# Graph network on one core: edge counts formed by halves of a group, with earlier and larger second-layer fills and no repeated matmuls

**Profile.** One profiled execution on the slowest core, in us unless ns is written; L12 is line 12 of the kernel. 1 busy time (PEld: TensorE's weight loads), 2 busy tenths in 40 slices (PEclk: granted clock), 3 DMA queues, 4 the chain that ended last, 5 costly groups with the idle time before them and its releaser, 6 DMA issues.

```text
span 568.1 us, 15671 instructions
## 1 busy us (share of the span) xinstructions
PE 473.3 (83%) x4912; PEld 384.3 (68%) x4912; DVE 443.3 (78%) x1717; ACT 327.1 (58%) x817; POOL 395.0 (70%) x423
## 2 busy tenths in 40 slices
PE   1387899888788888899878899889889889999894
PEld 0355677666576676687766677767667778777794
DVE  4499899898688768779778778887788886898462
ACT  1076677676466656556656556656566555665353
POOL 6777777777777777777777777777777777776000
PEclk9999999999698979888999888989999979999898
DMA  7623333333323333223333323333232332322022
GB/s 247 165 70 85 88 96 85 91 95 78 92 76 86 84 81 84 80 78 89 87 86 80 90 78 81 86 82 88 78 95 74 87 87 71 96 79 63 1 59 58
DMA packets 74341, 49.07 MB, mean 86 GB/s; under 512 B 53474, under 2 KB 67229, under 8 KB 74125
## 3 DMA queue, kind: packets, MB, share of 16 engines
q0 software_dynamic: 13312, 27.23, 17.1%
q1 hardware_dynamic: 60941, 20.77, 14.8%
HBM read 36.12 MB, written 1.60 MB: 66 GB/s over the span
## 4 chain that ended last, share of the span: by engine, by line
POOL 60%; issue 21%; PE 11%; DVE 3%; ACT 2%; DMA 1%; SPq 1%; POOLq 0%; DVEq 0%; ACTq 0%
POOL work L835 47%; POOL AT L835 13%; PE ps L870 7%; PE ps L927 1%; ACT AT L1083 1%; PE ps L943 1%; SPq L828 1%; PE ps L649 1%; DMA work<-in_x,idx 1%; DVE work L1019 1%; PE ps L914 0%; ACT rT L641 0%; PE ps L631 0%; DVE work L1053 0%; DVE work L1009 0%
## 5 line engine op out<-in xcount | busy, mean ns | idle before, releaser
L835 POOL DMA_INDIRECT work<-in_x,idx x336 | 318.4, 948 | 103.7 <-issue 101.5
L1083 ACT CAST AT<-ps 128x350 f32 x416 | 196.8, 473 | 69.4 <-ACT AT L1083 32.9
L943 PE MATMUL ps<-work 128*128 128x350 f16 x584 | 145.2, 325 | 21.4 <-ACT AT L1083 12.8
L1019 DVE TENSOR_SCALAR work<-ps,work 128x350 f16<-128x350 f16 x416 | 136.7, 393 | 1.1 <-issue 1.1
L870 PE MATMUL ps<-AT 128*128 128x128 bf16 (+1 forms) x1575 | 118.0, 229 | 0.4 <-DVE AT L722 0.4
L870 PEld LDWEIGHTS ps<-AT 128*128 128x128 f16 (+1 forms) x1575 | 101.1, 103 | 3.4 <-DVE AT L722 0.6
L914 PE MATMUL ps<-wc,work 99*128 99x128 bf16 x872 | 72.1, 232 | 31.8 <-DVE work L1053 15.1
L927 PE MATMUL ps<-work 128*128 128x39 f32 x672 | 92.1, 287 | 7.3 <-issue 5.9
L927 PEld LDWEIGHTS ps<-work 128*128 128x128 f32 x672 | 84.7, 198 | 18.2 <-issue 14.6
L1053 DVE TENSOR_TENSOR work<-ps,work 128x512 f32<-128x512 f32 x83 | 57.2, 689 | 49.2 <-DMA work<-in_x,idx 46.4
L835 POOL DMA_INDIRECT AT<-in_x,idx x80 | 75.5, 944 | 24.4 <-issue 24.1
(11 more groups left out here) (122 smaller groups left out, 432.3 us busy)
## 6 DMA issues: line engine op xcount, KB each, us to landing
work<-work SPq DMA_DIRECT2D x312, 32.0 KB
work<-in_x,idx POOLq DMA_INDIRECT x336, 2.4
work<-in_efT SPq DMA_DIRECT2D x52, 64.0 KB
hT<-in_xT SPq DMA_DIRECT2D x1, 1600.0 KB, 10.3
xb<-in_x SPq DMA_DIRECT2D x25, 64.0 KB
out<-work SPq DMA_DIRECT2D x6, 256.0 KB
AT<-in_x,idx POOLq DMA_INDIRECT x80
AT<-in_rows SPq DMA_DIRECT2D x1, 512.0 KB, 3.9
```

Source lines behind the costliest of these rows:

```text
L835: pool.indirect_dma_start(gathered_tile(u, j)[0:n, :], None, x, bass.IndirectOffsetOnAxis(idx[0:n, t:t + 1], 0))\
L943: mm = nc.tensor.matmul(psA[j % 2], own[j], mv[:, u % 2, j, :], start=True, stop=False, skip_group_check=True)
L1019: nc.vector.tensor_scalar(mv[:, k, j, :], iota_ps[:, 0:CCOLS], m_key[:, t:t + 1], None, ALU.is_equal).then_inc(mv_done, 1)
L1083: nc.scalar.copy(AT[:, :, bass.ds(base[j], CWIN)], psA[j % 2].rearrange("p (a w) -> p a w", w=CWIN)).then_inc(copied, 1)
```

**Old kernel.**

| | before |
|---|---|
| median of 3 runs | 571.32 us (570.45 to 571.83) |
| profiled execution, time / span | 569.88 us / 568.1 us |
| mean granted TensorE clock | 0.939 |
| PE / PEld busy | 473.3 us (83%) / 384.3 us (68%) |
| DVE busy | 443.3 us (78%) |
| ACT busy | 327.1 us (58%) |
| POOL busy | 395.0 us (70%) |

**Computes.**

```python
x = LN(x + GIN(x, edge_attr, src, dst))          # layer 1
x = LN(x + CONV(x, src, dst))                    # layer 2; 3125 nodes x 128, 53125 edges sorted by dst

GIN:  e = (edge_feat @ We1 + be1) @ We2 + be2
      msg = relu(e + node_feat[src])
      pooled = segment_sum(msg, dst)
      h = (1 + eps) * node_feat + pooled
      h = relu(bn1(h @ Wm1 + bm1)) @ Wm2 + bm2 ;  return bn2(h)
CONV: out1 = x @ W1.T + b1
      aggr = segment_sum(x[src], dst)
      return out1 + aggr @ W2.T + b2
```

**Patch.** The unit in which counts are formed becomes a half group of two tiles. A slot does two halves; in 20 slots (every fourth from 8 to 84) it does a third one, so that the counts are ahead of the sums by ten groups in the end, and the last ones are formed at slot 93. Chunks 5 and 6 of the output (blocks 20 to 24) are held until then (`HELD`), and their pairs go into the slots from 94 on, accumulating in their own PSUM banks. The room of a slot in matmuls is 15 from slot 20, 24 from 60, 30 from 76 and 48 from 93. The smallest sum that is opened has 8 pairs for 12, a node block counts as ready one slot later, three small steps of a node block stand elsewhere in the order of VectorE and ScalarE, chunk 5 is the first to be finished at the end, and nothing is repeated (`BUSY` and `FIRST_FEATURES` are 0). The diff whole:

```diff
--- before.py
+++ after.py
@@ -53,7 +53,7 @@
 
 
 NODE_SLOT = [last_group(q) + 1 for q in range(BLOCKS)]
-READY = 3
+READY = 4
 SLOTS = NODE_SLOT[-1] + READY
 BLOCK_OF_SLOT = {s: q for q, s in enumerate(NODE_SLOT)}
 
@@ -83,31 +83,33 @@
 
 
 FILL = 36
-LEAST = 12
+LEAST = 8
 LATER = 4
 
 
-EXTRA_FROM, EXTRA_EACH, EXTRAS = 8, 4, 0
+
+EXTRA_FROM, EXTRA_EACH, EXTRAS = 8,4,20
 
 
 def counted_in():
 
-    found, at = [], 0
+    halves = [(v, h) for v in range(GROUPS) for h in range(2)]
+    found = []
     for u in range(GROUPS):
-        n = 2 if u >= EXTRA_FROM and (u - EXTRA_FROM) % EXTRA_EACH == 0 and u < EXTRA_FROM + EXTRAS * EXTRA_EACH else 1
-        found.append(list(range(at, min(at + n, GROUPS))))
-        at = min(at + n, GROUPS)
+        extra = EXTRA_FROM <= u < EXTRA_FROM + EXTRAS * EXTRA_EACH and (u - EXTRA_FROM) % EXTRA_EACH == 0
+        found.append(halves[:2 + extra])
+        del halves[:2 + extra]
     return found
 
 
 COUNTED = counted_in()
-COUNT_SLOT = {v: u for u, vs in enumerate(COUNTED) for v in vs}
+COUNT_SLOT = {v: u for u, halves in enumerate(COUNTED) for v, _ in halves}
 HOLD_FROM = COUNT_SLOT[GROUPS - 1] + 1
-HELD = ()
-
-
-
-ROOMS = [(20, 15), (45, 18), (60, 24), (80, 30)]
+HELD = (5, 6)
+
+
+
+ROOMS = [(20, 15), (60, 24), (76, 30), (93, 48)]
 
 
 def room_of(u):
@@ -152,15 +154,15 @@
 
 
 
-BUSY, FIRST_FEATURES = 5000, 13
+BUSY, FIRST_FEATURES = 0, 0
 
 
 def repeats():
     counts, features = [0] * GROUPS, [0] * GROUPS
     for u in range(GROUPS - 4):
-        tiles = GROUP * len(COUNTED[u])
+        tiles = 2 * len(COUNTED[u])
         lacking = BUSY - tiles * (CCOLS + BLOCKS) - GEDGES - 2 * GROUP * 2 * WIN - PARTS * BLOCK * len(FILLERS[u])
-        if lacking > GEDGES:
+        if lacking > GEDGES and tiles == GROUP:
             counts[u] = 1
             lacking -= tiles * CCOLS
         features[u] = max(0, -(-lacking // GEDGES))
@@ -754,15 +756,13 @@
                     pe.wait_ge(copied, TILES)
                 node_z(pe, q)
 
-        def node_act_begin(act, u):
-            for q in at_slot(u, 3):
-                node_mid(act, q)
-
         def node_act_relu(act, u):
             for q in at_slot(u, 2):
                 node_turned(act, q)
 
         def node_act_end(act, u):
+            for q in at_slot(u, 3):
+                node_mid(act, q)
             for q in at_slot(u, 2):
                 node_hi(act, q)
             for q in at_slot(u, 1):
@@ -771,17 +771,19 @@
                 node_relu(act, q)
 
         def node_dve_begin(dve, u):
+            for q in at_slot(u, 4):
+                node_lo(dve, q)
+
+        def node_dve_early(dve, u):
             for q in at_slot(u, 3):
-                node_lo(dve, q)
-
-        def node_dve_hots(dve, u):
+                node_rest(dve, q)
+                node_res(dve, q)
+
+        def node_dve_late(dve, u):
             for q in at_slot(u, 1):
                 node_moments(dve, q)
 
         def node_dve_end(dve, u):
-            for q in at_slot(u, 2):
-                node_rest(dve, q)
-                node_res(dve, q)
             for q in at_slot(u, 1):
                 node_norm(dve, q)
 
@@ -928,24 +930,23 @@
                                           start=(j == 0), stop=(j == GROUP - 1))
                 mm.then_inc(p_done, 1)
 
-            def counts(u, of, times):
-                own = [ob[:, u % 2, j, :] for j in range(GROUP - 1)] + [ob_last[:, u % BUFS, :]]
-                ahead = [ob_last[:, (u - 1) % BUFS, :]] + own[:-1]
-                if of[0] == 0:
-                    pe.wait_ge(ob_done, u + 1)
-                    pe.wait_ge(mvc_done, u + 1)
-                for j in of:
-                    t = u * GROUP + j
+            def counts(v, h, times):
+                own = [ob[:, v % 2, j, :] for j in range(GROUP - 1)] + [ob_last[:, v % BUFS, :]]
+                ahead = [ob_last[:, (v - 1) % BUFS, :]] + own[:-1]
+                pe.wait_ge(ob_done, 2 * v + h + 1)
+                pe.wait_ge(mvc_done, 2 * v + h + 1)
+                for j in (2 * h, 2 * h + 1):
+                    t = v * GROUP + j
                     if t >= 2:
                         pe.wait_ge(copied, t - 1)
                     pe.wait_ge(mv_done, t + 1)
                     for _ in range(times):
-                        mm = nc.tensor.matmul(psA[j % 2], own[j], mv[:, u % 2, j, :], start=True, stop=False,
+                        mm = nc.tensor.matmul(psA[j % 2], own[j], mv[:, v % 2, j, :], start=True, stop=False,
                                               skip_group_check=True)
                     mm.then_inc(mv_used, 1)
 
                     nc.tensor.matmul(psA[j % 2].rearrange("p (a w) -> p a w", w=CWIN)[:, :, 0], ahead[j],
-                                     mvc[:, u % 2, j, :], start=False, stop=True, skip_group_check=True)\
+                                     mvc[:, v % 2, j, :], start=False, stop=True, skip_group_check=True)\
                         .then_inc(a_done, 1)
 
             def begun(u):
@@ -970,14 +971,16 @@
 
             features(0, 1 + FIRST_FEATURES)
             for u in range(GROUPS):
-                for v in COUNTED[u][:1]:
-                    counts(v, (0, 1), 1 + COUNTS_AGAIN[u])
+                for v, h in COUNTED[u][:1]:
+                    counts(v, h, 1 + COUNTS_AGAIN[u])
                 if u:
                     sums(u - 1)
-                for v in COUNTED[u][:1]:
-                    counts(v, (2, 3), 1 + COUNTS_AGAIN[u])
+                for v, h in COUNTED[u][1:2]:
+                    counts(v, h, 1 + COUNTS_AGAIN[u])
                 fill(FILLERS[u][:begun(u)])
                 node_pe_counts(pe, u)
+                for v, h in COUNTED[u][2:]:
+                    counts(v, h, 1 + COUNTS_AGAIN[u])
                 if u + 1 < GROUPS:
                     features(u + 1, 1 + FEATURES_AGAIN[u])
                 fill(FILLERS[u][begun(u):])
@@ -999,20 +1002,21 @@
                     .then_inc(evicted[s.bank], 1)
 
         def edges_dve(dve):
-            def one_hots(v):
-                k = v % 2
+            def one_hots(v, h):
+                k, tiles = v % 2, range(2 * h, 2 * h + 2)
                 if v >= 2:
-                    dve.wait_ge(a_done, GROUP * (v - 1))
-                for j in range(GROUP):
+                    dve.wait_ge(a_done, GROUP * (v - 1) - 1 + h)
+                for j in tiles:
                     own = ob[:, k, j, :] if j < GROUP - 1 else ob_last[:, v % BUFS, :]
                     t = v * GROUP + j
                     ins = nc.vector.tensor_scalar(own, iota_ps[:, 0:BLOCK], b_key[:, t:t + 1], None, ALU.is_equal)
                 ins.then_inc(ob_done, 1)
-                nc.vector.tensor_tensor(mvc[:, k, :, :],
-                                        iota_ps[:, 0:BLOCKS].unsqueeze(1).to_broadcast([P, GROUP, BLOCKS]),
-                                        c_key[:, v * GROUP:(v + 1) * GROUP].unsqueeze(2)
-                                        .to_broadcast([P, GROUP, BLOCKS]), ALU.is_equal).then_inc(mvc_done, 1)
-                for j in range(GROUP):
+                t = v * GROUP + 2 * h
+                nc.vector.tensor_tensor(mvc[:, k, 2 * h:2 * h + 2, :],
+                                        iota_ps[:, 0:BLOCKS].unsqueeze(1).to_broadcast([P, 2, BLOCKS]),
+                                        c_key[:, t:t + 2].unsqueeze(2).to_broadcast([P, 2, BLOCKS]),
+                                        ALU.is_equal).then_inc(mvc_done, 1)
+                for j in tiles:
                     t = v * GROUP + j
                     if v >= 2:
                         dve.wait_ge(mv_used, t - 2 * GROUP + 1)
@@ -1039,8 +1043,8 @@
                 nc.vector.tensor_tensor(to, psP, to, ALU.add).then_inc(added, 1)
 
             pieces = norms_dve(dve)
-            for v in COUNTED[0]:
-                one_hots(v)
+            for v, h in COUNTED[0]:
+                one_hots(v, h)
             windows(0)
             dve.wait_ge(h_scaled, 1)
             for u in range(GROUPS):
@@ -1058,9 +1062,9 @@
                         nc.vector.tensor_tensor(gathered_tile(u, j), psE[:, j * D:(j + 1) * D], gathered_tile(u, j),
                                                 ALU.add).then_inc(end_sum, 1)
                 if u + 1 < GROUPS:
-                    for v in COUNTED[u + 1][:1]:
-                        one_hots(v)
-                node_dve_hots(dve, u)
+                    for v, h in COUNTED[u + 1][:2]:
+                        one_hots(v, h)
+                node_dve_early(dve, u)
                 if 0 < u < GROUPS - 1:
                     add(u - 1)
                 if u + 1 < GROUPS:
@@ -1069,25 +1073,28 @@
                     (ef_split_lo if u % 2 else ef_split_rest)(dve, u // 2 + 2)
                 if u < len(pieces):
                     pieces[u]()
+                node_dve_late(dve, u)
+                if u + 1 < GROUPS:
+                    for v, h in COUNTED[u + 1][2:]:
+                        one_hots(v, h)
                 evict(dve, u)
```

(24 more changed lines are left out.)

**After the run.** Run time went up by 3.5%.

| | before | after |
|---|---|---|
| median | 571.58 us | 590.82 us (589.89 to 594.46, 4 runs) |
| ratio to before | | 1.0352 (95% interval 1.0306 to 1.0398) |
| profiled execution, time / span | 569.88 / 568.1 us | 589.89 / 587.9 us |
| mean granted TensorE clock | 0.939 | 0.870 |
| PE / DVE / ACT / POOL busy | 473.3 / 443.3 / 327.1 / 395.0 us | 485.3 / 449.5 / 326.2 / 395.7 us |

The kernel became 3.5% slower.

What follows compares the result with a forecast made beforehand. It took GpSimd's gathers to pace the slots up to about 525 us, with no gain there, and the outputs to bind behind them after the change. 571.3 - 9 = 562.3 us, range 558 to 571 us.

Steps and rivals of the forecast that it cites:

- The last stage: Behind the slots: second-layer matmuls left there take 12 us less, the outputs then bind, so 9 us is taken off.
- The late matmuls: Second-layer matmuls still left behind the slots: estimated at 190, 11 us, where 392 ran in 22.8 us before.
- the step that failed: In the GpSimd-paced slots: third halves' 33 us of VectorE work fits into its 46 us of waiting; no gain expected.
- The danger it named: In the slots: without repeats TensorE sits at half clock, the ring empties, GpSimd stalls, about 585 us; slower: 0.15.

**Why the prediction was wrong.**

The prediction forecast 562.3 us; the kernel took 590.8 us. It had two parts, one for the last stage and one for the slots ahead of it.

**The last stage: nearly as sized.** It said that fewer matmuls of the second layer would be left for the end, 12 us of them, that the outputs would then bind 3 us of this, and that 9 us would be gained. Measured from the start of the last group's sums to the end, the stage went from 42.4 to 34.3 us, 8.1 us less: 10.6 us less up to the last of these matmuls (34.4 to 23.8 us) and 2.4 us more behind it (8.0 to 10.4 us). The late matmuls were undersized: it had put them at 190, and 262 ran in the window from 562 us. Of the 100 pairs that `plan()` leaves for the end, 30 are of blocks 19 to 21, which had found no place in a slot; the prediction had allowed some 28 matmuls for such pairs, and they are 90.

**The slots: the step that failed.** Each of the 104 slots handles one group of edges and forms the counts of two halves (pairs of tiles); after the change 20 slots form a third half. The prediction said that the third halves would cost nothing, because the 33 us they bring forward on VectorE (30.7 us by the durations measured after the change) fit into the 46.4 us in which VectorE waits for gathered rows. That was bookkeeping of one engine's busy time against its own idle time, summed over the kernel. The time of a slot is not VectorE's busy time: it is the length of a chain that goes from VectorE's one-hots to TensorE's counts, through two PSUM banks (where TensorE writes its results), to ScalarE's copies and on to the next slot. The prediction gave ScalarE, 58% busy, no term at all in the slots. Two things in the change lengthen just that part:

- A third pair of tiles in 20 slots. These slots went from 4.69 to 7.08 us, against GpSimd's pace of 5.0 us. They lost 47.8 us, the others could win back 20 us, and the last sums began 27.9 us later (525.7 to 553.6 us). With the third halves, held chunks and rooms taken back the kernel took 576.1 us, and the last sums began at 528.9 us; where the rooms were still the same, up to slot 44, 14.2 us of this difference had already come about.
- A register load on ScalarE for each half. The diff shows it in one line, `load_bases` inside a loop over the halves, and the page does not count it as busy: ScalarE's busy time is the same (327.1 and 326.2 us). The loads went from 104 of 308 ns to 208 of 493 ns. With the loads put together and everything else as changed the kernel took 578.1 us (575.3 to 581.5); some 3.5 us of this gain lie behind the last slot with a third half. The idle time before ScalarE's copies rose from 69.4 to 125.8 us, but that sum is no measure of the loss: with the third halves taken back it was still 119.3 us.

**The main cause of the outcome is the longer chain through ScalarE in the 20 slots that form a third half.** Taking the third halves back brought 14.7 us of the loss back (590.8 to 576.1 us) although the last stage then took 45.0 us instead of 34.3. Doubling only ScalarE's copies of the third halves took the kernel from 590.8 to 604.4 us; taking 10.8 us of VectorE's compares out of the same slots left it at 589.9 us. The two parts share one slack: a slot with two halves took 4.53 us while the kernel was behind, some 0.5 us below GpSimd's pace. Without third halves the extra loads cost 1.6 us (576.1 to 574.5 us, within the spread of the runs), beside them 12.7 us (590.8 to 578.1 us).

**The danger it named can be seen, and is not the main cause.** The prediction's way to a slower kernel, with about 585 us, was that TensorE without its repeated matmuls falls to its half clock and GpSimd's ring runs empty. The sums of a group took 1.91 us instead of 1.06 us in the slots of the first 100 us, and GpSimd stalled 23.1 us. But from slot 52 to slot 84, with the sums at 1.06 us again, the nine slots with a third half took 6.92 us for 4.57, as much more as in the mean of all twenty. The kernel before with no matmul repeated took 572.0 us against 571.3 us, an unchanged time, with TensorE at the half rate in many slots. The changed kernel with the repeats put back had its sums at 288 ns a matmul instead of 320 and took 597.4 us, 6.5 us more. A stall that looks like what a theory foretold is no proof of it. TensorE was behind in a chain on which its counts waited for ScalarE's copies (61.3 us in all, matmuls and weight loads) and for VectorE's one-hots (58.2 us); with the third halves taken back it was 44.4 and 46.6 us.

What stays open: how much of the 7.08 us of such a slot would go with a third PSUM bank for the counts was not tried, nor the shorter ring of 8 buffers by itself, which ended at group 32 instead of 40. What the half rate adds to the first slots with a third half was not isolated either, since putting the rate back also put the repeated work back.

**What to carry to other kernels.**

When a change puts more work into a slot of a pipelined loop, follow the chain through all engines that hand the slot on, and compare its length in the slots that get the work with the pace-maker's, not one engine's busy time with its idle sum; a third pair through two PSUM banks is a serial step on two engines. Look for instructions that the busy share leaves out: register loads stand in front of every instruction behind them, and one in a loop over smaller pieces is paid once a piece. And test a low clock by itself before believing that it costs or that work repeated against it pays: in the kernel before, taking the repeats out changed nothing (572.0 us for 571.3).

**What the runs showed of the hardware.**

The column of the granted clock does not fit the durations in the first 100 us of the changed kernel. Two windows, and the sums' group in the stretches from 40 to 80 us and from 105 to 135 us:

```profile
60.00:80.00 20.00, 18.18 (x91) 13.29 (x91) 16.04 (x67) 11.61 (x30) 15.12 (x17) 1.00 0.31 83
105.00:135.00 30.00, 25.43 (x135) 18.19 (x134) 23.90 (x98) 16.91 (x42) 22.69 (x25) 0.54 0.31 81
```

```profile
L929 PE MATMUL ps<-work 128*128 128x39 f32 x38 | 9.1, 413 | 0.0
```

```profile
L929 PE MATMUL ps<-work 128*128 128x39 f32 x32 | 7.6, 413 | 0.0
```

The clock is given as 1.00, full speed (2.4 GHz), in the first window and as 0.54, nearly the half level (1.2 GHz), in the second, yet a 128x39 matmul took 413 ns in both stretches, and 282 ns (median, 60 to 160 us) in the kernel before. The duration of a known matmul is the better clock. The Trainium skill, page "TensorE: Matmul & The Clock Gate", section "Seeing it yourself", warns that on trn2 the recorded clock events have been observed to be unreliable and advises a cross-check against what a throttled clock costs; these rows agree.

The time of a register load went by more than the number of registers. A load of two on ScalarE took longer (median 493 ns) than one of four (median 308 ns). In the kernel with the loads put together, a load of four took 305 to 343 ns where it starts at the first tile of a group (first line, 24 to 62 us) and 895 to 970 ns where it starts at the third (second line, 69 to 84 us):

```profile
L992 ACTq TENSOR_LOAD <-bases x8: 305/310/343, 24.1 to 57.8; - x8
L992 ACTq TENSOR_LOAD <-bases x4: 895/920/970, 69.4 to 83.5; - x4
```

At such a place one load of four (920 ns) is hardly cheaper than two loads of two (493 ns each). Why was not looked into.
